# A fused adaLN attention and mixture-of-experts block: the last batch fills the experts' slots from the top, its causal mask is added by PE, and the layer norms move to DVE

**Profile.** The page is one execution under the profiler, slowest core; times in us unless marked ns, Lnnn a source line. Parts: engine busy times, 40 slices in busy tenths (PEclk is TensorE's granted clock), DMA queues, the critical chain, the costliest instruction groups (busy, mean ns, idle before and its releaser), DMA issues.

```text
span 583.2 us, 10906 instructions
## 1 busy us (share of the span) xinstructions
PE 496.8 (85%) x3462; PEld 268.2 (46%) x3462; DVE 367.5 (63%) x1236; ACT 304.2 (52%) x589; POOL 328.1 (56%) x633
## 2 busy tenths in 40 slices
PE   5789996998899899899899999895269999999930
PEld 2234253355255355355255455343225777777720
DVE  2389776678788888988788899426301333333453
ACT  3400675588478578678478668781203333333210
POOL 5230454355567677777677767787740555555560
PEclk7675599899899899999799999996568999999985
DMA  2678847647555546545334420202332445444059
GB/s 83 174 207 234 263 156 195 173 146 196 138 157 160 150 160 174 158 154 135 109 113 121 118 75 13 74 14 75 109 95 72 146 124 141 128 141 121 5 183 285
DMA packets 65968, 79.81 MB, mean 137 GB/s; under 512 B 7867, under 2 KB 55253, under 8 KB 63478
## 3 DMA queue, kind: packets, MB, share of 16 engines
q1 hardware_dynamic: 49878, 58.02, 35.8%
q10 hardware_dynamic: 10912, 13.05, 7.0%
q0 software_dynamic: 5120, 8.04, 4.1%
HBM read 41.12 MB, written 35.80 MB: 132 GB/s over the span
## 4 chain that ended last, share of the span: by engine, by line
PE 56%; POOL 11%; DMA 10%; DVE 9%; issue 6%; ACT 5%; SPq 2%; POOLq 0%; ACTq 0%; DVEq 0%
PE ps L741 10%; PE ps L759 10%; PE ps L566 9%; PE ps L609 9%; PE ps L589 7%; DVE ps L1059 4%; POOL prob L1449 3%; POOL slots_dram L1488 3%; DMA qrows<-mT 3%; DMA krows<-k_dram 3%; ACT ln L812 2%; PE ps L534 2%; PE ps L572 2%; PE ps L529 2%; ACT prob L860 2%
## 5 line engine op out<-in xcount | busy, mean ns | idle before, releaser
L860 ACT ACTIVATE prob<-ps 128x512 f32<-128x512 f32 (+1 forms) x352 | 183.8, 557 | 88.5 <-PE ps L589 80.4
L1059 DVE CUSTOM_DVE_ANT_0 ps<-ps,maskrow 128x512 f32<-128x512 f32 (+1 forms) x256 | 156.6, 637 | 42.6 <-PE ps L566 40.8
L1449 POOL TENSOR_SCALAR_AFFINE_SELECT prob<-prob 128x128 f32<-128x128 f32 (+2 forms) x352 | 116.6, 347 | 111.2 <-ACT prob L860 106.9
L566 PE MATMUL ps<-krows,qrows 72*128 72x128 bf16 (+3 forms) x512 | 138.4, 325 | 20.2 <-DMA krows<-k_dram 12.5
L589 PE MATMUL ps<-qrows,krows 75*128 75x128 bf16 (+3 forms) x512 | 129.8, 308 | 3.0 <-DMA qrows<-mT 1.8
L1540 POOL DMA_INDIRECT picks_dram<-qrows,dest x64 | 63.5, 992 | 71.1 <-DVE qrows L1322 55.8
L609 PE MATMUL ps<-prob,vpad 128*32 128x128 f32 (+3 forms) x1024 | 94.7, 473 | 3.4 <-POOL prob L1449 3.1
L566 PEld LDWEIGHTS ps<-krows,qrows 72*128 72x128 bf16 x512 | 48.5, 102 | 102.2 <-DVE negmax L1059 50.0
L974 ACT ACTIVATE qrows<-ps,b_sb 128x512 f32<-128x512 f32 x64 | 44.0, 688 | 91.0 <-PE ps L741 89.4
L1488 POOL DMA_INDIRECT slots_dram<-rows,index x64 | 64.9, 1014 | 25.8 <-issue 15.7
L1063 DVE TENSOR_REDUCE negmax<-ps 128x2 f32<-128x512 f32 (+1 forms) x96 | 62.1, 684 | 5.9 <-PE ps L572 4.9
(11 more groups left out here) (134 smaller groups left out, 510.3 us busy)
## 6 DMA issues: line engine op xcount, KB each, us to landing
qrows<-q_dram SPq DMA_DIRECT2D x48, 192.0 KB
krows<-k_dram SPq DMA_DIRECT2D x48, 192.0 KB
slots_dram<-empty ACTq DMA_DIRECT2D x16, 516.0 KB, 4.4
prob<-slots_dram SPq DMA_DIRECT2D x16, 516.0 KB, 3.9
k_dram<-kpart SPq DMA_DIRECT2D x40, 128.0 KB, 1.8
rows<-modB SPq DMA_DIRECT2D x8, 512.0 KB, 3.8
picks_dram<-zeros ACTq DMA_DIRECT2D x8, 512.0 KB, 4.8
vpad<-in_w SPq DMA_DIRECT2D x16, 256.0 KB, 3.1
```

What stands on the lines that cost most here:

```text
L566: last = mm(bank[:, i * w:(i + 1) * w], qrows[0:SROWS, b % 2, h, qb * P:(qb + 1) * P], krows[0:SROWS, b % 2, h, 0:w], start=(i == 0), stop ...
L860: fn(prob[:, s % PRING, 0:w], ps[:, TB + ring(s, TRING), 0:w], ACT.Exp, scale=SCALE)\
L1059: nc.vector.tensor_tensor_reduce(ps[:, SB_ + ring(s, SRING), 0:w], ps[:, SB_ + ring(s, SRING), 0:w], maskrow[:, T - w:T], -1.0, -NEG, ALU. ...
L1449: sel_(out=blk, in_=blk, compare_op=ALU.is_ge, fill=0.0, base=0, pattern=[[0, nh], [1, P]], channel_multiplier=-1).then_inc(S["masked"], 1)
```

**Old kernel.**

| | us |
|---|---|
| three runs | 584.3, 590.7, 594.21 |
| their median | 590.7 |
| the profiled execution | 584.89 |
| its span, first to last instruction | 583.2 |
| PE busy in it | 496.8 (85%) |
| DVE busy | 367.5 (63%) |
| ACT busy | 304.2 (52%) |
| POOL busy | 328.1 (56%) |

**Computes.**

```
h = layernorm(x) * (1 + ca) + sa                  # x: 8 batches x 512 tokens x 128
x = x + ga * causal_attention(h, Q, K, V, O)      # 16 heads of 8
h = layernorm(x) * (1 + cb) + sb
x = x + gb * moe(h)

def moe(x):                                       # 4096 tokens, 8 experts, the two best of each token
    sel  = one_hot(top2(x @ Wr + br)).sum(1)
    rank = cumsum(sel, axis=0) - sel              # tokens ahead of this one at the expert
    keep = (sel > 0) & (rank < cap)               # cap = 1024 slots for each expert
    xg   = x[slots]                               # 8 x 1024 rows
    out  = gelu(xg @ W1[e] + b1[e]) @ W2[e] + b2[e]     # 128 -> 512 -> 128
    return the sum over a token's experts of gate * out
```

**Patch.**

1. **Slots from the top.** Batch 7 gets `index` = expert x 1024 + 1023 - (its rank within batch 7); whether a token is kept is still decided by its rank over all batches. A table `TILES` sets the order of the tiles: the lower halves of experts 0 to 6, their upper halves, then both of expert 7. The slot loads of lower tiles wait for the scatters of batches 0 to 6 only. Fifteen loads of expert weights replace eight, with four weight buffers; gated rows have four buffers, with semaphores `picked0` to `picked3`.
2. **Batch 6's second half earlier.** Its places move by `SOON` (2 to 20 steps), its routing by 19 steps, its scatters by `SCATTER6_AT`; batch 5's scatters follow `SCATTER5_AT`.
3. **Tiles beside batch 7's end.** Transposes, ups, downs, gelus, copies, finishes and sends of the first tiles stand among batch 7's output part by the tables `SLOT_T_AT` to `SEND_AT`.
4. **Batch 7's mask on PE.** Each of its 44 units of shifted scores gets one more product (L641 of the changed kernel), identity times a matrix `late` that is -1e30 above the diagonal; POOL's masks of batch 7 go, and its sums wait for `expd`.
5. **Norms on DVE.** `normalised` becomes four DVE instructions `(x - mean) * rstd`; POOL's two instructions for the offset go.
6. **Idle products.** The eight in front of the first score go; 7, twice 4 + 5, and 3 stand in the first two batches' preparation, and 10 + 8 + 4 between batch 7's sums and the first tile instead of 14 + 12.
7. Other jobs of `AT` move by one to four steps.

```diff
+LOWS = 7
+TILES = [(e, 0) for e in range(LOWS)] + [(e, 1) for e in range(LOWS)] + [(e, k) for e in range(LOWS, E) for k in range(2)]
+LOAD_OF = [sum(TILES[i][0] != TILES[i - 1][0] for i in range(1, t + 1)) for t in range(2 * E)]
...
-SCATTER_AT = [ROUTE + g for g in (15, 21, 34, 35, 37, 47, 48, 52)]
+SCATTER_AT = [ROUTE + g for g in (16, 21, 34, 34, 37, 44, 48, 55)]
+ROUTE_SOON = 19
+SCATTER6_AT = [ROUTE + g for g in (-5, -1, 2, 3, 6, 6, 7, 7)]
...
+            def load_slots(t):
+                e, k = TILES[t]
+                if t >= 4:
+                    sp.wait_ge(S["y_done"], NT * (t - 3))
+                    sp.wait_ge(S["dest_done"], t - 3)
+                sp.wait_ge(S["scattered0"], 16 * 2 * NT * (B // 2))
+                sp.wait_ge(S["scattered1"], 16 * 2 * NT * (B // 2 - 1 + k))
...
-                pe.wait_ge(S["masked"], UB * b + UH * half + GROUPS[g][-1] + 1)
+                pe.wait_ge(S["expd" if b == B - 1 else "masked"], UB * b + UH * half + GROUPS[g][-1] + 1)
...
+                if b == B - 1:
...
+                    diag = bank[:, 0:nh * w].rearrange("p (n w) -> p n w", n=nh)[:, :, 0:P]
+                    last = mm(diag, identb[:, :], late[:, None, :].to_broadcast([P, nh, P]), start=False, stop=True,
+                              skip_group_check=True)
...
-            pe.wait_ge(S["scattered1"], last)
-            idle_products(12, M)
-            slots_T(0)
-            slots_T(1)
-            up(0)
...
+                x = n - SHIFT - UB * B
+                for g, count in WARM_AT:
+                    if x == g:
+                        pe.wait_ge(S["expd"], UB * B)
+                        idle_products(count, 4)
...
-                if n == SCORE:
-                    pe.wait_ge(S["k3"], 1)
-                    idle_products(8, SB_)
...
-                for j in range(NT):
-                    fn(l_[:, j, :], x_[:, j, :], ACT.Identity, bias=off[:, j:j + 1], scale=rstd[:, j:j + 1])\
-                        .then_inc(S[f"s{z}_norm"], 1)
...
+                for j in range(NT):
+                    ts(l_[:, j, :], x_[:, j, :], mv[:, j, 0:1], rstd[:, j:j + 1], ALU.subtract, ALU.mult)\
+                        .then_inc(S[f"s{z}_norm"], 1)
...
+                if s == R_SEL and b == B - 1:
+                    dve.wait_ge(S["r_carry"], b)
+                    tt(ahead[:, :, :, :], hot[:, :, :, :],
+                       carry[:, None, None, :].to_broadcast([P, 2, NT, E]), ALU.mult).then_inc(S["r_ahead"], 1)
...
+                    first = E * CAP + (CAP - 1 if b == B - 1 else 0)
...
+                for b in range(B):
+                    for z in range(2 * NT):
+                        if scatter_place(b, z) == n:
+                            scatter(b, z)
+                for t, g in enumerate(SEND_AT):
+                    if x == g:
+                        send(t)
```

More of the change, by code:

```diff
@@ L463, in _ @@
[L463 to L471 removed]
+            for t in range(4, 2 * E):
+                if LOAD_OF[t] != LOAD_OF[t - 1]:
+                    load_expert(LOAD_OF[t])
+                load_slots(t)
@@ L702, in step @@
                     value_rows(b)
+                    if not earlier(b):
+                        idle_products(3, SB_)
                 b = at(n, "o0_T")
@@ L904, in prefill, with gelu @@
                         .then_inc(S["zeroed"], 16)
+            def gelu(n):
+                if not earlier(n):
+                    act.wait_ge(S["b_in"], 32)
+                if earlier(n, 2):
+                    act.wait_ge(S["y_mm"], n - 1)
+                for k in range(NF):
+                    act.wait_ge(S["hid_mm"], NF * n + k + 1)
+                    fn(hid[:, n % 2, k, :], ps[:, k, :], ACT.Gelu,
+                       bias=b1_sb[:, NF * TILES[n][0] + k:NF * TILES[n][0] + k + 1]).then_inc(S["hid_done"], 1)
             def step(n):
@@ L1490, in scatter, with send @@
                                         oob_is_err=False).then_inc(S[f"scattered{b % 2}"], 16)
+            def send(n):
+                if not earlier(n):
+                    pool.wait_ge(S["zeroed"], 16 * ZEROS)
+                pool.wait_ge(S["dest_done"], n + 1)
+                for j in range(NT):
+                    pool.wait_ge(S["y_done"], NT * n + j + 1)
+                    pool.indirect_dma_start(picks, bass.IndirectOffsetOnAxis(dest[:, n % 4, j:j + 1], 0),
+                                            yout[:, n % 4, j, :], None, bounds_check=2 * N - 1,
+                                            oob_is_err=False).then_inc(S[f"picked{n % 4}"], 16)
             def step(n):
```

445 lines of the change are left out of this document (242 added, 203 removed).

**After the run.** New time over old: 0.961, so faster.

The changed kernel takes 567.1 us, median of four runs (562.9 to 576.6), against 590.7 before: a ratio of 0.961 (95% interval 0.949 to 0.973), 3.9% faster. The prediction was 558, range 546 to 574. The profiled execution has a span of 564.1, against 583.2, where the sum had said 554.8. Some executions run longer at a lower granted clock: the ratios leave them out, the medians in us count them, and the profiled execution of e6 (clock 0.868) is one.

What follows compares the result with a forecast made beforehand. Bound: PE, serving one serial chain for 41.05 us after the last sums, then alone the chain through the tiles. 583.2 - 29.0 + 7.6 - 2 - 2 - 3 = 554.8 span, 556.5 with 1.7 around it; forecast 558, between that and 562; range 546 to 574.

Steps and rivals of the forecast that it cites:

- the rival of the queues: First expert tiles: POOL's and DVE's queues hold up the tiles, as sends stand behind batch 7's scatters; 566 to 579, chance 0.20.
- The tail gains 29 us less the interleaving: From the last attention sums to the first expert product: experts start 29.0 us earlier, of which the interleaving loses 7.6.
- S: Start of the experts, claimed 12.0 us after the copy of the last sums ends, where it was 41.05.
- the nine units: Batch 7's last nine units, behind batch 6's rank product on PE; some 5 us of exponentials, putting the rank about 8 us before the copy's end.
- The warning that the clock could be low when the tiles start: Gap before the experts: clock falls, first four tiles at half rate, 30 us more; 578 to 592, gain gone, chance 0.09.
- The interleaving, 7.6 us: First tiles beside batch 7's end: waits 5.5 and batch 7's own products 2.1; up(7) starts 57.3 us after the experts start.
- The masks, -2: Batch 7's last attention stretch: 44 masks on PE cost 3.5 us there but free the sums from POOL; 2 us gained.
- The norms, -2: Layer norms of all batches, ACT to DVE at 0.2 us an instruction; 2 us gained in all, bounds -8 and +8.
- The start, -3: Before the first score: eight idle products of 2.48 us leave the chain, 28 others stand in gaps; 3 us gained.
- The other moved places, nothing: Other jobs moved one to four steps: queues keep their order of waits, DVE's 7.4 idle us a batch hide them; nothing.
- Batch 6's early half, no cost to the attention: Batch 6's second half moved 19 places forward among batch 7's units; the sum had no term for a cost to attention.
- The rival that DVE paces the attention: Two norms per batch, held by POOL: gain gone at 0.54 us lost per instruction, 2% slower at 0.75; slower, chance 0.04.

Runs made afterwards that it cites:

- e6: The kernel before with the changed kernel's places for all batches (moves of one to four steps) and nothing else; 588.9 us, ratio 0.986.
- e4: The changed kernel with 24 idle products instead of 4 behind batch 7's projection, in front of the first tile; 562.1 us, ratio 0.952.
- e5: The changed kernel with eight buffers of destinations instead of four and tile 2's finish behind tile 4's copy on DVE; 561.8 us, ratio 0.946.
- e3: The changed kernel with batch 7's causal masks back on POOL; 574.4 us, ratio 0.970.
- e1: The changed kernel with both layer norms back on ACT, POOL's two offset instructions back, and batch 6's second norm two steps earlier; 569.3 us, ratio 0.966.
- e11: The changed kernel run once more, with nothing changed; 566.3 us, ratio 0.961.
- e8: The changed kernel with the start's idle products as before: eight in front of the first score, none in the gaps; 568.3 us, ratio 0.962.
- e12: The changed kernel with the edits of e4 and e5, and the split's third step and POOL's h2 pair where the kernel before had them; 556.9 us, ratio 0.942.
- e2: The changed kernel with POOL's two h2 instructions four steps earlier, batch 6 where it was; 559.0 us, ratio 0.944.
- e10: The changed kernel with the edits of e4 and e5, and POOL's h2 pair six steps earlier; 571.7 us, ratio 0.969.
- e9: The changed kernel with batch 6's second half where every other batch has it, its eight scatters in one piece behind its index; 570.7 us, ratio 0.965.
- e7: The changed kernel with the edits of e2, e4 and e5 together; 556.4 us, ratio 0.939.

**Why the prediction was right, and where 9 us went.**

The time lies in the stated range, 9 us above the forecast and a microsecond above the band that was given 0.62 (546 to 566). By its time alone it stands among the times of the rival of the queues (566 to 579), but that is not what happened: the tiles came as the sum had them, and the missing time was lost in the attention.

*The tail gains 29 us less the interleaving:* right in its mechanism. The scatters took 9.04 for the eight (9.0), landed 2.23 later (2.2), the load took 3.74 (3.73). Two terms of S were small misses: the index came 3.6 us before the end of the copy with its first scatter, not 5.3 (the estimate from the nine units put it 1.7 too early), and from the load to the first up it was 2.9 instead of 2.37, since PE had been idle and ran the transposes at half clock. Together 14.4 for 12.0. The warning that the clock could be low when the tiles start came true for the first tile only, and e4 shows its price.

*The interleaving, 7.6 us:* 57.6 against 57.3 from up(0) to up(7). The longest wait, up(4) behind finish(2), was to be 2.5 us and was 2.61; T(6) waited 0.87 for 0.8 and T(7) 1.25 for 1.2. The first, 1.0 for tile 4's slots, did not come, and up(0) and up(1) took 9.06 instead of 8.47, at half clock at first; that the total is right to 0.3 is in part luck. That the cause is DVE's order is shown by e5, which takes 4 us of it away; the pace of POOL's queue as a rival is out.

*The masks, -2:* the step failed in its size. I held PE's busy share in that stretch (31.40 of 36, to become 34.9) against it, as if its rows were all work; in the changed kernel the same window has 32.42. The last stretch is 2.7 us shorter than before, and e3 gives 5 to 7 in all.

*The norms, -2:* 0.29 us an instruction (18.3 us over 64) instead of 0.2, and no measurable gain after the start (e1). The rival that DVE is held fell for the norms: their longest row is 0.435, though at 154.72 four of them (1.15 us) ran beside POOL's masks. By the rule of the Trainium skill (SBUF — State Buffer, Who interferes with whom) a tensor-scalar in a two-port mode could have been held; in this form none was. What was held are products with both inputs in SBUF, as the rule says and as the earlier trace rows had shown. Casts with a single input were held as well (1.94 us at 325.61 of e11).

*The start, -3:* 1.0 at the first sums (e8), inside the noise: kernels with the changed kernel's start have them between 80.8 and 84.3.

*The other moved places, nothing:* this is the step that failed. They were costed at nothing because every queue keeps its order and DVE has 7.4 idle us a batch. But they lay small products and casts of DVE's split beside POOL's longest pair in each batch (e6 shows the holds in the kernel before, once it has these places). DVE's idle time doesn't cover that, since PE waits at that point for maxima, and the price is less the wait of 1.1 us than the half clock that may follow it (4.3 us under e11). Which of the moves does it is not shown: h2 came one step earlier and the split's third step two steps earlier, but e12 puts both back and still has held steps of the split and PE's waits behind them. That the place of h2 alone changes the time by 8 and by 15 us is shown by e2 and e10. The moves also have a gain that the sum lacks: of the 9.0 us of lead at batch 5 neither the norms (e1) nor the start (e8) account for it, since both have batch 5's sums within 1.2 us of the changed kernel's; that the moved places bring it is likely and not shown. I had the mechanism in the earlier trace rows and applied it to the norms alone.

*Batch 6's early half, no cost to the attention:* also wrong, by 4.5 us (e9); the sum only asked when its index is ready.

*The rival that DVE paces the attention* has a slip in its working that the forecast doesn't rest on: the gain without the norms' 2 is 28.4 - 2 = 26.4, not 30.4, so its limits are 0.47 and 0.68 us an instruction, and 607 at 0.9. The norms' rows of at most 0.435 in all stay below either.

Together: masks -7.1, norms -0.7, start about -1, early half +4.5, the pair's place +3.2 (e2) give -1 at the last sums, where -0.3 was measured. This agreement proves nothing. Each term comes from single executions that differ by 2 us and more, the start's is taken at the first sums (at the last, e8's execution would give +5.4), and the moves' own gain has no term in it.

**What to carry to other kernels.**

When a table of places is shifted by a step or two, look at which small DVE instructions (products with two SBUF inputs, casts) then run beside which POOL instructions, whether PE waits for them, and not only at the order within each queue: two steps of two POOL instructions were worth 15 us here. Where an edit makes PE idle for a few us, price the time at half clock that may come behind the wait too. Before a fall of the clock is put down to a place in the program, run the same kernel again: here the falls stood elsewhere. When tiles are pulled ahead into a serial tail, write down for each engine in order what stands in front of each copy; three of the four waits worked out that way were right to about a tenth of a us, and two of them could be removed by eight buffers of a small table and one changed place.

**What the runs showed of the hardware.**

A DVE instruction of 128x32 that takes 0.19 us by itself can stand for up to 3.8 us beside POOL: a product with both inputs in SBUF (3.81 at 182.77 in e7, 3.70 at 235.59 in e10), and also a cast with one input (1.94 at 325.61 in e11, 1.88 at 186.26 in e12).

Where such a hold ends differs from row to row. In e7 and e10 the two rows named end when POOL's uninterrupted run ends, masks included. The row at 319.44 of the changed kernel ends with POOL's `rows` (321.35), though four masks follow without a gap to 322.31, and in the earlier trace rows the comparison at 393.13 takes 0.27 while POOL's masks run on. What decides between these is not shown. The comparison at 322.36 of the changed kernel took 0.19, POOL having ended its masks at 322.31.

PE's granted clock fell to 1.2 GHz during or up to 2 us after waits of PE's products of 0.9 to 3.7 us (322 in the changed kernel, 233 in e12, 187 in e7, 240 in e10), and it came back 7 to 17 us later. Behind other waits of about 1 us it did not fall: 0.91 at 328.27 in e11, 1.09 at 279.85 in the changed kernel.
